# One transformer layer on eight cores: the kernel rewritten around transposed x, pipelined token groups and an expert search done ahead

### What does this kernel compute?

```python
def attn(x, Wq, Wk, Wv, Wo):            # x: 8 x 2048 x 1024, 64 key columns
    Q = elu(x @ Wq.T) + 1.0
    Kf = elu(x @ Wk.T) + 1.0
    V = x @ Wv.T
    KV_sum = cumsum(Kf[..., :, None] * V[..., None, :], axis=1)
    K_sum = cumsum(Kf, axis=1)
    num = einsum('bsk,bskm->bsm', Q, KV_sum)
    den = einsum('bsk,bsk->bs', Q, K_sum)[..., None]
    return num / (den + 1e-06) @ Wo.T

def ffn(x, Wg, W1, b1, W2, b2):          # E = 8 experts, F = 4096
    Sm = swapaxes(softmax(einsum('bsh,eh->bse', x, Wg)), 1, 2)
    G, I = top_k(Sm, 512)                # each expert picks 512 of the 2048 tokens
    ex = take_along_axis(x[:, None], I[..., None], axis=2)
    h1 = gelu(einsum('bekh,ehf->bekf', ex, W1) + b1[None, :, None, :])
    out = einsum('bekf,efh->bekh', h1, W2) + b2[None, :, None, :]
    return zeros_like(x).at[batch, I].add(G[..., None] * out)

x = layernorm(x + attn(x, Wq, Wk, Wv, Wo))
x = layernorm(x + ffn(x, Wg, W1, b1, W2, b2))
```

### What was edited?

Nearly the whole program is rewritten. The host hands x over transposed, in four groups of 512 tokens, in float32, and the small weights in the layout that TensorE takes. Each group is read once, cast by ScalarE and GpSimd, and projected; its work is interleaved on TensorE with the norm and the gate of the group before (`ymm`), where TensorE transposes x back into PSUM and adds the attention output there. The threshold of expert 0 is searched alone, five bits a round in six rounds; those of experts 1 to 7 are searched during the W1 matmuls of expert 0, three bits a round in ten rounds. The tokens of an expert are ranked, turned into a one-hot matrix and picked by matmuls; their rows are gathered by four indirect DMAs and transposed on TensorE, for expert e + 1 during the second half of W2 of expert e. The ring has 13 slots. The final norm of all rows is done by VectorE during the last expert (`fstats`), and the 512 rows of that expert are kept in SBUF, normed at the end and written over their places in the output. The lines that matter, of some 1,200 new ones:

```diff
+NG = 4
+NCH = 16
+RING = 13
+NPC = 16
...
+            def fload(c):
+                if c == 0:
+                    sync.wait_ge(s_add, 64 * 7)
+                if c < NFB:
+                    if fb_piece[c // 2] is not None:
+                        sync.wait_ge(s_h, 4 * (fb_piece[c // 2] - 112 + 1) + 224)
+                else:
+                    sync.wait_ge(s_fst[c % NFB], 16 * (c // NFB))
+                sync.dma_start(out=fb[c % NFB],
+                               in_=x1acc[128 * c:128 * (c + 1), :]
+                               ).then_inc(s_fld[c % NFB], 16)
+
+            def fstore(c):
+                sync.wait_ge(s_fn, c + 1)
+                sync.dma_start(out=out_d[128 * c:128 * (c + 1), :],
+                               in_=fb[c % NFB]).then_inc(s_fst[c % NFB], 16)
+
+            fload(0)
+            fload(1)
+            for c in range(2, NCH):
+                fload(c)
+                fstore(c - 2)
...
+            def gather(e):
+                gpsimd.wait_ge(s_id, e + 1)
+                if e == 0:
+                    gpsimd.wait_ge(s_y, NCH)
+                    for i in range(4):
+                        gpsimd.wait_ge(s_xb[i], 64)
+                for s in range(4):
                     gpsimd.indirect_dma_start(
+                        xg[:, s, :], None, x1b_d, IOA(idx[:, e, s:s + 1], 0),
+                    ).then_inc(s_gat[s], 16)
+
+            def adds(e):
+                if e == 0:
+                    for i in range(4):
+                        gpsimd.wait_ge(s_xs[i], 64)
+                else:
+                    gpsimd.wait_ge(s_add, 64 * e)
+                gpsimd.wait_ge(s_ev, 8 * (e + 1))
+                for s in range(4):
                     gpsimd.indirect_dma_start(
+                        x1acc, IOA(idx[:, e, s:s + 1], 0), outsb[:, s, :], None,
+                        compute_op=ALU.add).then_inc(s_add, 16)
+
+            xcast(0)
+            xcast(1)
+            gpsimd.wait_ge(s_x[2], 16)
+            gpsimd.wait_ge(s_x[3], 16)
+            for gi in range(6):
+                wload(gi)
+            for g in range(NG):
+                if g + 2 < NG:
+                    xcast(g + 2)
+                for c in range(4):
+                    xconv(4 * g + c)
+            gpsimd.wait_ge(s_nt, 2 * NG)
+            gpsimd.wait_ge(s_y, NCH)
+            wload(6)
+            wload(7)
+            for i in range(4):
+                gpsimd.wait_ge(s_xb[i], 64)
+            wload(8)
+            for i in range(4):
+                gpsimd.wait_ge(s_xs[i], 64)
+            wload(9)
+            wload(10)
+            gather(0)
+            wload(11)
+            wload(12)
+            for gi in range(RING, E * NPC):
+                e, k = divmod(gi - RING, NPC)
+                wload(gi)
+                if k == 0 and e > 0:
+                    adds(e - 1)
+                if e == 0 and k == 10:
+                    gather(1)
+                if 0 < e < 7 and k == 3:
+                    gather(e + 1)
+            gpsimd.wait_ge(s_add, 64 * 7)
+            for s in range(4):
+                gpsimd.indirect_dma_start(
+                    outsb[:, s, :], None, x1acc, IOA(idx[:, 7, s:s + 1], 0),
+                ).then_inc(s_row, 16)
+            for i in range(NFB):
+                gpsimd.wait_ge(s_fst[i], 16 * ((NCH + NFB - 1 - i) // NFB))
+            for s in range(4):
+                gpsimd.wait_ge(s_rn, s + 1)
+                gpsimd.indirect_dma_start(
+                    out_d, IOA(idx[:, 7, s:s + 1], 0), outsb[:, s, :], None,
+                ).then_inc(s_fin, 16)
+            gpsimd.wait_ge(s_fin, 64)
...
+            def ymm(g, c):
+                cc = 4 * g + c
+                yt = yy[cc % 2]
+                cs = slice(128 * c, 128 * (c + 1))
+                if c == 0:
+                    tensor.wait_ge(s_x[g], 16)
+                    if g == 0:
+                        tensor.wait_ge(s_cf, 16)
+                        tensor.wait_ge(s_ge, 1)
+                        tensor.wait_ge(s_wot, 16)
+                if cc >= 2:
+                    tensor.wait_ge(s_x1, cc - 1)
+                for j in range(8):
+                    tensor.matmul(yt[:, 128 * j:128 * (j + 1)], xf[g][:, j, cs], IDF,
+                                  is_transpose=True, start=(j % 4 == 0), stop=False)
+                if cc >= 1:
+                    tensor.wait_ge(s_lg, cc)
+                lo_ = 9 * c
+                for j in range(8):
+                    tensor.matmul(b7[:, lo_:lo_ + 9], xf[g][:, j, cs], wgc[:, j, :],
+                                  start=(j == 0), stop=False)
+                if c == 0:
+                    tensor.wait_ge(s_nt, 2 * g + 2)
+                tensor.matmul(b7[:, lo_:lo_ + 9], ndtf[:, cs], gws[:], start=False, stop=True)
+                tensor.matmul(yt[:, 0:512], ndtb[:, cs], wot[:, 0:512], start=False, stop=True)
+                tensor.matmul(yt[:, 512:1024], ndtb[:, cs], wot[:, 512:1024],
+                              start=False, stop=True).then_inc(s_y, 1)
+
...
+            for g in range(1, NG):
+                ymm(g - 1, 0)
+                attn(g)
+                ymm(g - 1, 1)
+                if g + 1 < NG:
+                    proj(g + 1)
+                ymm(g - 1, 2)
+                num(g)
+                ymm(g - 1, 3)
+                trn(g)
...
+            for r in range(6):
+                tensor.wait_ge(s_q5, r + 1)
+                tensor.matmul(b6[:, 0:31], onb[:], cnt[:], start=True, stop=True
+                              ).then_inc(s_p5, 1)
+            rank(1, 0)
+            pick(0)
+            for s in range(4):
+                extr(0, s)
...
+                        if kk == 0:
+                            tensor.wait_ge(s_sm, NG)
+                            tensor.transpose(b7[:, 0:128], sm[:].rearrange("p c e -> p (c e)"),
+                                             IDF).then_inc(s_t8, 1)
+                        for r in range(10):
+                            if kk == 1 + (5 * r) // 2:
+                                tensor.wait_ge(s_q3, r + 1)
+                                tensor.matmul(b6[:, 0:7], EG, cnt3[:],
+                                              start=True, stop=True).then_inc(s_p3, 1)
+                        if kk == 25:
+                            tensor.wait_ge(s_lb, 1)
+                            tensor.transpose(b6[:, 0:128], lob[:], IDF).then_inc(s_lp, 1)
+                        if kk == 28:
+                            rank(7, 1)
+                    elif kk == 9 and e < 7:
+                        pick(e + 1)
...
+                    if e == 7 and hh == 1:
+                        for q in range(4):
+                            gi = e * NPC + 12 + q
+                            tensor.wait_ge(s_w[gi % RING], 32 * (gi // RING + 1))
+                        for s in range(4):
+                            bankwait(s)
+                            for q in range(4):
+                                mm = w2mm(q, s, range(8))
+                            mm.then_inc(s_o, 1)
...
+                        if hh == 1 and e < 7 and q in (1, 2):
+                            if q == 1:
+                                tensor.wait_ge(s_bc, 2 * e + 2)
+                            extr(e + 1, 2 * (q - 1))
+                            extr(e + 1, 2 * (q - 1) + 1)
...
+            def dv(ins):
+                ins.then_inc(s_vs, 1)
+                n_vs[0] += 1
+                vector.wait_ge(s_vs, n_vs[0])
...
+            candf = cand[:].bitcast(F32)
+            sm0 = sm[:, :, 0:1].rearrange("p c o -> p o c")
+            for r in range(6):
+                sh = 25 - 5 * r
+                if r == 0:
+                    vector.wait_ge(s_ci, 16)
+                    cfr = ci[:, C_K5:C_K5 + 31].bitcast(F32)
+                else:
+                    cfr = candf
+                dv(vector.tensor_tensor(cmp5[:], sm0.broadcast_to((128, 31, 16)),
+                                        cfr.unsqueeze(2).broadcast_to((128, 31, 16)),
+                                        ALU.is_ge))
+                with nc.allow_low_precision(reason="0/1 counts <=16 exact in bf16"):
+                    vector.reduce_sum(cnt[:].unsqueeze(2), cmp5[:], AX).then_inc(s_q5, 1)
+                if r == 0:
+                    nrm_b(15)
+                if 1 <= r <= 4:
+                    gsplit(3, r - 1)
+                vector.wait_ge(s_p5, r + 1)
+                dv(vector.tensor_scalar(mk[:], b6[:, 0:31], float(KSEL) - 0.5, None,
+                                        ALU.is_ge, ALU.add, accum_out=kst[:]))
+                dv(vector.tensor_scalar_mul(ksh[:], kst[:], float(1 << sh)))
+                dv(vector.tensor_tensor(lo[:], lo[:], ksh[:], ALU.bitwise_or))
+                if r < 5:
+                    dv(vector.tensor_tensor(
+                        cand[:], ci[:, C_K5 + 31 * (r + 1):C_K5 + 31 * (r + 2)],
+                        lo[:].broadcast_to((128, 31)), ALU.bitwise_or))
...
```

(245 more changed lines are left out.)

1621 lines of the change are left out of this document (671 added, 950 removed).

### Where does the old version spend its time?

How to read it: one execution, slowest core, us unless ns; L and a number is a source line. 1 busy time by engine, 2 the same in 40 slices (tenths; PEclk the granted TensorE clock), 3 DMA queues, 4 the chain that set the end, 5 groups by cost and what they waited for, 6 DMA issues and landing times.

```text
span 1870.9 us, 15771 instructions; the slowest of 8 cores (1841.9 to 1870.9 us)
## 1 busy us (share of the span) xinstructions
PE 1098.5 (59%) x4924; PEld 524.3 (28%) x4924; DVE 311.7 (17%) x1061; ACT 291.1 (16%) x539; POOL 330.1 (18%) x436
## 2 busy tenths in 40 slices
PE   0115434343100059939999649999559999499500
PEld 0102323232000024314444214444224444144200
DVE  1104233323255200100000000000000100000064
ACT  0001222222000022013021013031012030031032
POOL 1200000000000323115152115071124161020100
PEclk9999555555555579969999869999779999799855
DMA  9980111111500069999999989999999999971354
GB/s 116 148 162 9 56 45 68 46 68 45 14 1 1 26 122 150 122 104 175 169 166 172 154 83 188 174 143 182 183 68 183 157 159 186 178 137 22 71 186 147
DMA packets 154610, 214.47 MB, mean 115 GB/s; under 512 B 105508, under 2 KB 105636, under 8 KB 154530
## 3 DMA queue, kind: packets, MB, share of 16 engines
q0 software_dynamic: 68480, 164.72, 53.6%
q1 hardware_dynamic: 77794, 48.72, 15.9%
q10 hardware_dynamic: 8256, 0.03, 0.6%
HBM read 295.12 MB, written 75.56 MB: 198 GB/s over the span
## 4 chain that ended last, share of the span: by engine, by line
PE 38%; DMA 19%; SPq 17%; DVE 11%; issue 7%; POOL 3%; ACT 3%; DVEq 1%; ACTq 0%; POOLq 0%
SPq L444 15%; PE ps_a L713 9%; PE ps_b L713 9%; DMA compact<-xbf,off_i 5%; DMA exT<-compact 4%; PE ps_g L662 3%; PE ps_n L738 3%; PE ps_c L738 3%; PE ps_b L738 3%; PE ps_a L738 3%; DMA out<-ring 3%; POOL compact L498 2%; DMA exT<-b 2%; DVE ovl L871 1%; ACT exT L1043 1%
## 5 line engine op out<-in xcount | busy, mean ns | idle before, releaser
L498 POOL DMA_INDIRECT compact<-xbf,off_i x128 | 127.5, 996 | 609.3 <-issue 607.5
L713 PE MATMUL ps_a<-exT,ring 128*128 128x512 bf16 x832 | 205.0, 391 | 0.3
L713 PE MATMUL ps_b<-exT,ring 128*128 128x512 bf16 x832 | 201.1, 386 | 0.0
L1091 ACT ACTIVATE big<-ps_a,b1f 128x512 bf16<-128x512 f32 x128 | 87.9, 687 | 705.0 <-PE ps_a L713 702.9
L481 POOL DMA_DIRECT2D ring<-w x106 | 62.3, 587 | 484.5 <-PE ps_b L713 296.9
L697 PE MATMUL ps_tr<-identb_s,exT 32*128 32x32 bf16 x32 | 2.1, 179 | 199.8 <-DMA exT<-compact 198.6
L713 PEld LDWEIGHTS ps_b<-exT,ring 128*128 128x128 bf16 x832 | 82.9, 100 | 103.1 <-issue 8.7
L713 PEld LDWEIGHTS ps_a<-exT,ring 128*128 128x128 bf16 x832 | 82.5, 100 | 102.3 <-issue 8.8
L738 PE MATMUL ps_n<-ring,big 128*128 128x512 bf16 x432 | 111.0, 380 | 0.0
L738 PE MATMUL ps_c<-ring,big 128*128 128x512 bf16 x432 | 111.0, 380 | 0.0
L738 PE MATMUL ps_b<-ring,big 128*128 128x512 bf16 x432 | 111.0, 380 | 0.0
(11 more groups left out here) (193 smaller groups left out, 1078.2 us busy)
## 6 DMA issues: line engine op xcount, KB each, us to landing
ring<-w POOLq DMA_DIRECT2D x212, 512.0 KB, 25.5
ovl<-w POOLq DMA_DIRECT2D x44, 512.0 KB, 26.7
ovl<-x SPq DMA_DIRECT2D x16, 512.0 KB, 4.2
x1acc<-ovl SPq DMA_DIRECT2D x16, 512.0 KB, 2.9
ring<-x1acc SPq DMA_DIRECT2D x16, 512.0 KB, 4.5
out<-ring SPq DMA_DIRECT2D x16, 512.0 KB, 5.2
xbfd<-x POOLq DMA_DIRECT2D x8, 512.0 KB, 27.5
compact<-xbf,off_i POOLq DMA_INDIRECT x128, 30.6
```

The costliest lines, as they stand in the source:

```text
L498: gpsimd.indirect_dma_start(compact[e], IOA(off_i[:, ct, e:e + 1], 0), xbf[:, ct, :], None, bounds_check=bcreg[0], oob_is_err=False,).then ...
L713: mm = tensor.matmul(psum[:, 0:KSEL], slot[gi % RING][:, kt, 128 * jj:128 * (jj + 1)], exT2[e % 2][:, kt * KSEL:(kt + 1) * KSEL], start=(k ...
L1091: scalar.activation(h1T(kk), psum[:, 0:KSEL], AF.Gelu_apprx_tanh, bias=b1f[:, kk, e:e + 1]).then_inc(s_affn, 1)
```

### How fast was the old version?

| what | value |
| --- | --- |
| time, median of 3 runs | 1943.44 us (1865.55 to 1972.6) |
| span of the profiled execution, slowest core | 1870.9 us |
| spans of the eight cores | 1841.9 to 1870.9 us |
| TensorE matmul busy | 1098.5 us (59%), 4924 instructions |
| VectorE / ScalarE / GpSimd busy | 311.7 / 291.1 / 330.1 us |
| DMA | 214.47 MB, mean 115 GB/s |
| the chain that ended last, by engine | TensorE 38%, DMA 19%, SyncE's queue 17%, VectorE 11% |
| 1790 to 1871 us (final norm) | TensorE busy 0, VectorE 40.32 us, 162 GB/s |

### What was expected?

The prediction split the kernel into a latency front, experts with 889 us of matmuls at full clock, and a final norm. It summed 235 + 950 + 25 (waits on weights) + 50 (end) = 1260 us, range 1170 to 1370.

### Did it help?

New time over old: 0.6625, so faster.

The kernel after takes 1242.84 us in the median (1241.57 to 1288.55, 4 runs) against 1948.85 us (1865.55 to 1972.6, 4 runs): a ratio of 0.6625, 95% interval 0.6542 to 0.6709. The ratio is of the fast executions alone, since in some executions of either kernel the cores of one die show a lower granted clock and the time is some per cent longer (1288.55 us is one of these). The forecast was 1260 us, range 1170 to 1370.

The account below looks back on a forecast made before the run.

Parts of the forecast that it names:

- the front: Stretch up to the first expert matmul, called latency in the kernel before (to 676 us); forecast at some 235 us after.
- the experts: Stretch of the expert matmuls: 889 us at full clock stay, 950 us with added work, plus 25 us for weights.
- the end: Stretch behind the experts with the final norm, 108 us in the kernel before; forecast at 50 us after.
- the time to the first projected group: Opening of the kernel after, until the first token group is projected: about 35 us.
- the 16 chunks: Chunks before the experts: perhaps 8 us each instead of 18.2, as groups overlap and dependent steps go.
- a search round: Threshold search before the experts: six longer rounds at 5 us each.
- ranking, picking and gathering: Last work before the first expert matmul, transposing included: 40 us.
- the overlap of the groups: Before the experts: groups overlap and dependent steps go, so a chunk takes perhaps 8 us instead of 18.2.
- Wait for compacted rows: TensorE's 198.6 us of waiting, placed between 676 and 1763 us, for rows through busy DMA queues; claimed to go.
- Work added to the experts: On TensorE, transposes, picks and bias matmuls: some 5 us an expert; ten search rounds in expert 0: perhaps 20 us.
- Waits for weights: Among the experts: some 20 MB an expert needs 172 GB/s, against 165 GB/s seen at share 1.00; 25 us allowed.

### Why the forecast of 1260 us held although its terms did not

The time fell by a third because the front, in which the kernel before ran chains of small dependent steps, went from 675.5 to 207.9 us, 467.7 of the 631 us between the two traces; another 158.9 us came from experts 0 to 6, where TensorE no longer waits 150.6 us for compacted rows. That the total came within 20 us is luck, as three errors cancelled: the front was forecast 27 us too long, the experts 58 us too long, the end 65 us too short.

- **Front, forecast 235 us, measured 207.9 us.** Of its terms, the time to the first projected group was put at 35 us and is 21.3 us, the 16 chunks at 8 us each and take 8.4 us, a search round at 5 us and takes 3.4 us, and ranking, picking and gathering at 40 us and take 25.8 us. The mechanism, fewer dependent steps, is right for the search: with the bisection of the kernel before cut from 34 steps to 17, it fell from 126.3 to 63.4 us, 3.7 us a step, all of it on the path to the first expert. The forecast took 4 us, from a sum of waits that holds one of 23.6 us for the gate values. For the shorter chunks it named the overlap of the groups first. With the groups put one after another again, the first expert starts 22 us later, and the stage still takes 161 us where the kernel before took 329 us; so most of that gain is not overlap. What remains is x arriving transposed and four chunks handled by one operation; that these do it is argued from the code and was not isolated. Nor was the start: up to its first projection the kernel before takes 143.5 us, in which it loads and transposes the small weights and sends x through DRAM, and the kernel after 15.0 us. These 128.5 us are work that the host now does, or that is no longer needed.
- **Wait for compacted rows, said to stand between 676 and 1763 us with 198.6 us.** The wait did go, but this step failed in its size: 48.0 us of it stand ahead of expert 0 and were already in the front, so they were counted twice; 150.6 us stand between experts. The cause was named as rows coming through busy DMA queues. With eight of nine transposing reads replaced by plain reads in the kernel before, the 150.6 us fell to 51.5 us and the time to 0.94 of before, so two thirds go with the transposing reads. Whether they cost by holding the queue that issues them or by landing late was not told apart.
- **Work added to the experts, forecast 5 us an expert and 20 us for the search in expert 0.** Measured: an expert takes 113.1 us, 2 us above its 512 matmuls of 0.217 us, and expert 0 takes 12.3 us more than the others. That the search is covered was right: with all searches ahead of expert 0 the last expert starts 44.5 us later.
- **Waits for weights, forecast 25 us, measured none.** The step that failed is the reading of 165 GB/s at DMA share 1.00, over 120 us among the experts of the kernel before, as what the DMA engines can give. TensorE was busy in all of these 120 us, so it waited for no weight there, and the 165 GB/s were what was asked for, with scatters and transposing reads in it. The kernel after moves 173 GB/s at share 1.04 through a whole expert with TensorE busy in all 113 us, and 274 GB/s at share 0.95 in its first 31 us. So in these kernels a share near 1.00 was no ceiling on the bytes.
- **End, forecast 50 us after the last matmul could have ended, measured 114.7 us** (1012.11 + 113.1 to 1239.9). This is the term most out of size. The forecast rightly saw the norm of the 16 chunks as a chain of small steps ahead of the evictions. It left out that the chain starts only when the rows of the last expert have come, at 1097 us, 85 us into that expert: the adds of expert 6, issued from 1020.9 to 1026.5 us, are waited for until 1078.0 us, and the gather lands 14.6 us after its last issue. From there VectorE's chain, with the loads of the rows in it, takes 143 us to the end. Where the evictions stand in the chain hardly matters: with them put first, TensorE's 73 us of waiting vanished, that stretch took 143 to 148 us on the eight cores instead of 141 to 146, and the kernel took 1254.8 us instead of 1242.8 us. With the adds of expert 6 left out it took 1234.9 us, because the gather, issued 44 us earlier, then landed 47.9 us after its issue. TensorE's largest wait was worth nothing, since the engine that it waits for sets the end anyway.

How such a chain looks in the timeline of VectorE, kernel after (start us, busy us, line and operation):

```profile
1106.18 0.17 DVE L1020 TENSOR_SCALAR fvt<-fmv 128x2 f32<-128x2 f32 x1
1106.45 0.17 DVE L1021 TENSOR_SCALAR fi<-fvt 128x2 int32<-128x2 int32 x1
1106.73 0.17 DVE L1023 TENSOR_SCALAR fy<-fi 128x2 int32<-128x2 int32 x1
1107.00 0.16 DVE L1026 TENSOR_TENSOR ft<-fy 128x2 f32<-128x2 f32 x1
1107.26 0.16 DVE L1027 TENSOR_TENSOR ft<-ft,fvt 128x2 f32<-128x2 f32 x1
```

Two numbers a partition take 0.17 us, and the next step starts 0.27 us after the one before: 19 such steps are 5.1 us of the 13 to 14 us that a pair of chunks takes in the stretch of the first six pairs. Another 17.9 us in all are waits for rows, since a load goes out only behind a store of the pair before. The Trainium skill, page "VectorE: DVE Perf Modes", section "The TRN2 errata — SBUF-src ops pay a fixed extra latency per instruction", says that operations of VectorE with a source in SBUF pay a fixed extra cost per instruction. The trace agrees that a fixed part weighs most here: 128x2 takes 0.17 us, and 128x1024, 512 times the elements, takes 0.81 us.

### What carries over to other kernels?

Sum a kernel by stretches between marks of the chain, and ask of each wait in which stretch it stands: a wait must not be counted in two stretches, and one for an engine that sets the end anyway is worth nothing. Make dependent steps few and wide, and put the search for later work under matmuls that run regardless; here the cover was worth 44.5 us and the overlap of groups 22 us. Before work is moved under the last stage, write down when its inputs can be there: in this kernel the adds and the gather, when issued among or right behind weight DMAs, were there some 50 us after their issue.

### What did the hardware show that was not expected?

- A transposing read of the kernel before holds SyncE's queue while it is issued: 72 of them took 1.16 to 15.99 us each, 7.4 us in the median, and landed 26.0 us after issue in the median. Nine in a row for one expert began at 1014.4 us and the last landed at 1103.0 us.
- An indirect DMA that GpSimd issued right behind weight DMAs landed 47.9 us after its issue; the same gather landed 14.6 us after, when it was issued 48 us behind the last weight DMA. The Trainium skill, page "DMA: Bandwidth & Descriptors", section "Issuing engines are not separate DMA queues", says that DMAs of all issuing engines run on the same 16 DMA engines and interleave; the two landing times agree with that, and do not tell whether the order within GpSimd's own queue or the sharing of the engines costs more.
- Rows gathered plainly and transposed on TensorE cost the experts little: two blocks of eight 128x128 transposes take 1.88 us at the clock ahead of expert 0, and an expert with its 32 transposes, its pick and its bias is 2 us longer than its matmuls.
